# Query and key products from high and low f32r parts, value product by key tiles, and another order ahead of the loop

**Profile.** The page is one execution under the profiler, slowest core; times in us unless marked ns, Lnnn a source line. Parts: engine busy times, 40 slices in busy tenths (PEclk is TensorE's granted clock), DMA queues, the critical chain, the costliest instruction groups (busy, mean ns, idle before and its releaser), DMA issues.

```text
span 2245.1 us, 47093 instructions
## 1 busy us (share of the span) xinstructions
PE 2057.6 (92%) x13206; PEld 1270.0 (57%) x13206; DVE 1678.7 (75%) x2765; ACT 1476.4 (66%) x3375; POOL 1210.9 (54%) x1399
## 2 busy tenths in 40 slices
PE   6899999998999999989999999898999995599888
PEld 2555555555555555655555656565656553366666
DVE  6778787877777878777778787777787872677776
ACT  3677777776767777767777777676776770256554
POOL 1567676766666767666667676666676761000000
PEclk9999999999999999999999999999999997699999
DMA  8577777777777777776777677767676775000000
GB/s 298 139 177 185 175 174 174 177 183 186 178 184 174 172 172 183 178 195 169 187 171 181 164 192 178 192 164 191 164 188 164 192 178 167 0 6 0 5 5 5
DMA packets 152000, 346.06 MB, mean 154 GB/s; under 512 B 38584, under 2 KB 60088, under 8 KB 150720
## 3 DMA queue, kind: packets, MB, share of 16 engines
q1 hardware_dynamic: 151872, 344.92, 62.0%
HBM read 60.34 MB, written 9.70 MB: 31 GB/s over the span
## 4 chain that ended last, share of the span: by engine, by line
PE 59%; DVE 14%; issue 10%; SPq 9%; ACT 4%; DMA 2%; POOL 1%; DVEq 1%; POOLq 0%; ACTq 0%
PE SB L973 15%; PE PVB L986 11%; SPq L317 7%; PE PJ L918 7%; PE PJ L1087 7%; PE SB L1078 4%; DVE MIN L731 4%; PE PJ L922 4%; PE OAC L995 3%; PE PJ L944 3%; PE PJ L936 3%; ACT PR L555 2%; ACT PR L545 2%; DVE Y L715 2%; DVE Z L715 1%
## 5 line engine op out<-in xcount | busy, mean ns | idle before, releaser
L545 ACT ACTIVATE PR<-SB,MIN 128x512 f32<-128x512 f32 x1024 | 695.3, 687 | 462.4 <-DVE MIN L731 461.5
L731 DVE TENSOR_REDUCE MIN<-SB 128x2 f32<-128x1024 f32 x512 | 622.5, 1216 | 314.4 <-PE SB L973 311.7
L426 POOL TENSOR_SCALAR PR<-PR,RC 128x512 f32<-128x512 f32 x770 | 523.7, 693 | 480.7 <-DVE RC L736 480.5
L748 DVE STREAM_TRANSPOSE TR<-PR 128x1024 f32<-128x1024 f32 x514 | 629.7, 1225 | 46.5 <-DMA PT<-TR 34.7
L986 PE MATMUL PVB<-PT,VV 128*64 128x256 f32 x4160 | 510.5, 388 | 24.2 <-DMA PT<-TR 24.1
L986 PEld LDWEIGHTS PVB<-PT,VV 128*64 128x64 f32 x4160 | 280.9, 137 | 231.5 <-issue 122.8
L973 PE MATMUL SB<-KH,QH 64*128 64x512 f32 x1024 | 255.6, 496 | 47.5 <-ACT PR L545 45.9
L918 PE MATMUL PJ<-HTC,WQKV 128*128 128x512 f32 x516 | 257.1, 621 | 13.2 <-DVE F L753 12.4
L973 PEld LDWEIGHTS SB<-KH,QH 64*128 64x128 f32 x1024 | 95.4, 183 | 284.1 <-ACT PR L545 142.5
L570 ACT ACTIVATE PT<-SB,TR 128x512 f32<-128x512 f32 x144 | 101.6, 705 | 163.5 <-PE SB L1078 152.8
L545 ACT ACTIVATION_READ_ACCUMULATOR PR<-SB,MIN 128x1 f32 x1024 | 206.4, 202 | 0.0
(11 more groups left out here) (116 smaller groups left out, 2521.6 us busy)
## 6 DMA issues: line engine op xcount, KB each, us to landing
PT<-TR SPq DMA_DIRECT2D x2064, 128.0 KB, 2.4
KR<-keys_of_positions SPq DMA_DIRECT2D x131, 256.0 KB, 2.7
keys_of_positions<-PT SPq DMA_DIRECT2D x8, 1024.0 KB, 5.6
Y<-H SPq DMA_DIRECT2D x16, 256.0 KB, 2.7
WQKV<-in SPq DMA_DIRECT2D x5, 768.0 KB, 7.6
WQKV<-in SPq DMA_DIRECT2D x5, 576.0 KB, 5.3
TR<-in SPq DMA_DIRECT2D x11, 256.0 KB, 5.4
WO<-in SPq DMA_DIRECT2D x5, 512.0 KB, 5.5
```

Of the source, the lines that this page charges most:

```text
L426: last = nc.gpsimd.tensor_scalar(pr, pr, RC[:, n % 4, h:h + 1], 1.0, ALU.mult, ALU.mult)
L545: nc.scalar.activation(PR[:, n % 4, h, :], SB[n % 2][:, h * 512:h * 512 + 512], ACT.Exp, bias=MIN[:, n % 4, h:h + 1], scale=-1.0, accum_ou ...
L731: v.tensor_reduce(MIN[:, n % 4, :], SB[n % 2][:, :].rearrange("p (h s) -> p h s", h=2), AX_X, ALU.min).then_inc(min_ok, 1)
L748: v.transpose(TR[:, p % 2, :, :, q, :].rearrange("p j a r -> p a j r"), PR[:, n % 4, :, :].rearrange("p h (k j r) -> p (h k) j r", k=KT, r ...
```

**Old kernel.**

| what | value |
|---|---|
| time, median of 3 runs | 2250.31 us (2244.94 to 2270.26) |
| the profiled execution: its time, its span | 2246.93 us, 2245.1 us |
| busy, share of the span | TensorE 92%, VectorE 75%, ScalarE 66%, GpSimd 54% |
| stretch 260 to 1860 us: TensorE, VectorE, ScalarE, GpSimd busy | 1528.7, 1237.3, 1140.5, 1061.6 us of 1600 |
| granted TensorE clock in that stretch | 1.00 |
| chain that ended last: normalising operations at L715 | 2% (Y) and 1% (Z) |
| first scores of the loop; scores of the second pair, in the chain | 68.10 us; 80.32 us |
| ahead of them in the chain: HTC copied; six memsets in the chain (L672 to L681) | 49.3 us; 7.2 us in all |
| L317, a transfer PT<-TR, 128 KB, from issue to landing | median 2.4 us |
| L414, GpSimd TENSOR_TENSOR 128x512, the longest kind of GpSimd work beside the loop | median 1274 ns |

**Task.**

```python
h = layernorm(x) * (1 + ca) + sa                 # x: 4 x 512 x 128
for i in range(4):                               # layers
    q, k, val = split(h @ W_qkv[i], 3)           # 128 -> 3 x 1024, 16 heads of 64
    kr = r @ W_r[i]                              # keys of positions
    AC = einsum('bqhd,bkhd->bhqk', q + u, k)
    BD = einsum('bqhd,khd->bhqk', q + v, kr)
    prob = softmax((AC + BD) / 8)
    vec = einsum('bhqk,bkhd->bqhd', prob, val)
    h = layer_norm(h + vec @ W_o[i], ln1_g[i], ln1_b[i])
    ff = relu(h @ W_ff1[i] + b_ff1[i]) @ W_ff2[i] + b_ff2[i]
    h = layer_norm(ff, ln2_g[i], ln2_b[i])
x = x + ga * h                                   # then the expert branch
```

**Change tried.** The query and key products of the loop are no longer one f32 product each. They are three f32r products with a high and a low part of the weights (WQK) and of the input (HTS): high by high, high by low, low by high. The weights' parts are made ahead: in each item a quarter of the next layer's weights is loaded into F, split by GpSimd and stored to a tensor in DRAM; the last item of a layer loads them. The input's parts are made by ScalarE and GpSimd after the transpose. For the first pair the products stay in f32. The value product goes over key tiles with all 512 queries in one matmul, where it went over two halves of 256 queries; its two calls take two key tiles each, and the first waits for all 16 transfers of the pair. In steps with an f2 fill it comes behind the fill. Y and Z are normalised with another VectorE instruction. Layer norm and feed-forward parameters are loaded among the transfers of the second item of a layer, where they all came behind the first item; and the loop over the items in the transfer queue's program is unrolled. Ahead of the loop, GpSimd does most memsets and the modulation of three of the four sequences, the first product waits for one layer's W_r only, and the key terms are made between the keys of positions. X, WM and CB share memory with VV, KR and KS, and are loaded or made again at the end.

```diff
-    MOVED = 16 * KT * KT // 2
+    MOVED = 16 * KT * KT
...
+    C_AT, K_AT = 22, 25
...
+    SPLIT_AT, LOW_H_AT = 8, 26
+    QUARTER = HD // B
+    KRS_AT = [("kr", i) for i in range(L * PAIRS)]
+    FIRST, FIRST_ON = places(KRS_AT[:C_AT] + [("c", 0)] + KRS_AT[C_AT:K_AT] + [("k", 0), ("q", 0)] + KRS_AT[K_AT:] + [("v", 0)], 0)
...
+        HTS = sb("HTS", [P, 2, S], F32R)
...
-        WQKV = sb("WQKV", [P, QKV])
+        WQK = sb("WQK", [P, 2, 2, HD], F32R)
+        WV = sb("WV", [P, HD])
...
+        X = VV[:, :, :, :].rearrange("p a b c -> p (a b c)")
+        WM = KR[:, :, :].rearrange("p a b -> p (a b)")[:, 0:6 * D]
+        CB = KS[:, :].rearrange("p (b n) -> p b n", b=B)
...
+        RAW = F[:, 0, :].rearrange("p (t n) -> p t n", t=2)
+        PARTS = F[:, 1:3, :].bitcast(F32R)
...
-        mv_in = [[sem(f"mv{i}{half}_in") for half in "ab"] for i in range(2)]
+        mv_in = [sem(f"mv{i}_in") for i in range(2)]
...
             def load_w(l, i):
                 n, m = w_parts[i]
-                sp.dma_start(WQKV[:, :].rearrange("p (t n) -> p t n", t=3)[:, :, n:m],
-                             wqkv_d[l].rearrange("d (t n) -> d t n", t=3)[:, :, n:m]).then_inc(ld_w[i], 16)
+                for part in range(2):
+                    sp.dma_start(WQK[:, part, :, n:m].bitcast(F32), parts_d[l, part, :, :, n:m]).then_inc(ld_w[i], 16)
+                sp.dma_start(WV[:, n:m], wqkv_d[l][:, 2 * HD + n:2 * HD + m]).then_inc(ld_w[i], 16)
...
-                                     ).then_inc(mv_in[p % 2][i // 2], 16)
-            def load_item(l, it, nl, before={}, after={}):
+                                     ).then_inc(mv_in[p % 2], 16)
...
+            def load_raw(nl, it, b):
+                cols = bass.ts(b, QUARTER)
+                sp.dma_start(RAW, wqkv_d[nl][:, 0:2 * HD].rearrange("d (t n) -> d t n", t=2)[:, :, cols]).then_inc(ld_raw, 16)
+            def store_parts(nl, it, b):
+                cols = bass.ts(b, QUARTER)
+                wait_alone(sp, lo_ok, it + 1)
+                for part in range(2):
+                    sp.dma_start(parts_d[nl, part][:, :, cols],
+                                 F[:, 1 + part, :].rearrange("p (t n) -> p t n", t=2)).then_inc(st_w, 16)
...
+                    if p == 0:
+                        load_raw(next_l, it, b)
+                    if p == 2:
+                        store_parts(next_l, it, b)
...
             with sp.Fori(0, L) as l:
-                it = sp.snap(l * B)
-                load_item(l, it, l, {2: lambda: next_wo(l, it)})
-                next_o(l, it)
-                with sp.Fori(1, B - 1) as b:
-                    load_item(l, sp.snap(l * B + b), l)
-                it = sp.snap(l * B + (B - 1))
                 nl = sp.snap((l + 1) & (L - 1))
-                load_item(l, it, nl, after={1: lambda: next_w(nl, it, 0), 4: lambda: next_w(nl, it, 1)})
+                for b in range(B):
+                    it = sp.snap(l * B + b)
+                    if b == 0:
+                        load_item(l, it, b, l, nl, {2: lambda: next_wo(l, it)})
+                    elif b == 1:
+                        load_item(l, it, b, l, nl, after={0: lambda: next_ln(l, it), 1: lambda: load_ff(l)})
+                    elif b < B - 1:
+                        load_item(l, it, b, l, nl)
+                    else:
+                        load_item(l, it, b, nl, nl, after={1: lambda: next_w(nl, it, 0), 4: lambda: next_w(nl, it, 1)})
...
-            nc.gpsimd.memset(tr1[:, S:], 0.0)
+            nc.gpsimd.memset(tr1[:, S + 2 * HD:], 0.0)
+            nc.gpsimd.memset(PR[:, 2:4, :, :].rearrange("p a b c -> p (a b c)"), 0.0)
+            nc.gpsimd.memset(CRP[:, :, :].rearrange("p a b -> p (a b)").bitcast(F32), 0.0)
+            nc.gpsimd.memset(H[:, B * S:(B + 1) * S], 0.0)
+            nc.gpsimd.memset(ONE[:, :].bitcast(F32), 0.0).then_inc(zero_ok, 1)
...
+            def split(it):
+                wait_alone(pool, ld_raw, it * 16 + 16)
+                nc.gpsimd.tensor_copy(PARTS[:, 0, :], F[:, 0, :]).then_inc(hi_ok, 1)
+                wait_alone(pool, hi_ok, it + 1)
+                nc.gpsimd.tensor_tensor(PARTS[:, 1, :], F[:, 0, :], PARTS[:, 0, :].bitcast(F32), ALU.subtract).then_inc(lo_ok, 1)
+            def low_h(signal, value):
+                wait_alone(pool, signal, value)
+                nc.gpsimd.tensor_tensor(HTS[:, 1, :], HTC[:, :], HTS[:, 0, :].bitcast(F32), ALU.subtract).then_inc(hl_ok, 1)
...
+            for t in range(KT, NT):
+                last = nc.gpsimd.tensor_scalar(H[:, t * D:(t + 1) * D], X[:, t * D:(t + 1) * D], MV[:, t, 0:1], RS[:, t:t + 1],
+                                               ALU.subtract, ALU.mult)
+            last.then_inc(hx_ok, 1)
+            pool.wait_ge(hx_ok, 1)
+            for b in range(1, B):
+                last = nc.gpsimd.tensor_tensor(hs[b], hs[b], rows(b, 1), ALU.mult)
+            last.then_inc(hx_ok, 1)
+            pool.wait_ge(hx_ok, 2)
+            for b in range(1, B):
+                last = nc.gpsimd.tensor_tensor(hs[b], hs[b], rows(b, 0), ALU.add)
+            last.then_inc(h2_ok, 1)
...
+                    if n == SPLIT_AT:
+                        split(it)
+                    if n == LOW_H_AT:
+                        _, k, m = BODY["h", 0]
+                        low_h(bank_in[k], on_bank[k] + m)
...
                 elif kind == "h":
-                    nc.scalar.copy(HTC[:, :], bank[:, :]).then_inc(bank_in[k], 1)
+                    nc.scalar.copy(HTC[:, :], bank[:, :])
+                    nc.scalar.copy(HTS[:, 0, :], bank[:, :]).then_inc(bank_in[k], 1)
...
-            v.memset(H[:, B * S:(B + 1) * S], 0.0)
-            v.memset(PR[:, :, :, :].rearrange("p a b c -> p (a b c)"), 0.0)
-            v.memset(SUM[:, :, :], 1.0)
-            v.memset(MIN[:, :, :], 0.0)
-            v.memset(VV[:, 2:4, :, :].rearrange("p a b c -> p (a b c)"), 0.0)
-            v.memset(VEC[:, :, :].rearrange("p a b -> p (a b)"), 0.0)
-            v.memset(CRP[:, :, :].rearrange("p a b -> p (a b)").bitcast(F32), 0.0)
-            v.memset(ONE[:, :].bitcast(F32), 0.0)
-            v.memset(OAC[:, :], 0.0)
-            v.memset(RC[:, :, :], 0.0).then_inc(zero_ok, 1)
...
-                        last = v.tensor_scalar(part, part, MV[:, t, 0:1], RS[:, t:t + 1], ALU.subtract, ALU.mult)
+                        last = v.scalar_tensor_tensor(out=part, in0=part, scalar=MV[:, t, 0:1], in1=RS[:, t:t + 1].to_broadcast([P, D]),
+                                                      op0=ALU.subtract, op1=ALU.mult)
...
-                    for half in range(2):
-                        wait_alone(dve, mv_in[p % 2][half], moves + (p // 2 + 1) * MOVED)
+                    wait_alone(dve, mv_in[p % 2], moves + (p // 2 + 1) * MOVED)
...
                 if kind in ("q", "k"):
-                    c = (0 if kind == "q" else HD) + p % PAIRS * P
-                    ins = mm(bank[:, :], WQKV[:, c:c + P], HTC[:, :], start=True, stop=True)
+                    t, c = int(kind == "k"), slice(p % PAIRS * P, p % PAIRS * P + P)
+                    if table is FIRST:
+                        ins = mm(bank[:, :], RAW0[:, t, c], HTC[:, :], start=True, stop=True)
+                    else:
+                        mm(bank[:, :], WQK[:, 0, t, c], HTS[:, 0, :], start=True, stop=False)
+                        mm(bank[:, :], WQK[:, 0, t, c], HTS[:, 1, :], start=False, stop=False)
+                        ins = mm(bank[:, :], WQK[:, 1, t, c], HTS[:, 0, :], start=False, stop=True)
                 elif kind == "v":
-                    c = 2 * HD + p % PAIRS * P
+                    c = p % PAIRS * P
                     for q in range(KT):
-                        ins = mm(bank[:, q * P:(q + 1) * P], HTC[:, q * P:(q + 1) * P], WQKV[:, c:c + P],
+                        ins = mm(bank[:, q * P:(q + 1) * P], HTC[:, q * P:(q + 1) * P], WV[:, c:c + P],
...
             def values(p, half, pairs, moves):
-                wait_alone(pe, mv_in[p % 2][half], moves + ((p + 2) // 2 + 1) * MOVED)
                 if half == 0:
+                    wait_alone(pe, mv_in[p % 2], moves + ((p + 2) // 2 + 1) * MOVED)
                     wait_alone(pe, vec_in, pairs + (p + 3))
-                for a in range(KT):
+                for a in range(2 * half, 2 * half + 2):
                     for h in range(2):
                         r = slice(h * DH, (h + 1) * DH)
-                        ins = mm(PVB[r, half * 256:half * 256 + 256], VV[:, p % 4, a, r],
-                                 PT[:, p % 2, 2 * half:2 * half + 2, h, a, :], start=(a == 0), stop=(a == KT - 1))
+                        ins = mm(PVB[r, :], VV[:, p % 4, a, r], PT[:, p % 2, :, h, a, :], start=(a == 0), stop=(a == KT - 1))
...
-                    if q >= 2:
+                    if q >= 2 and not sums_first(n):
...
                         if key == ("k", PAIRS):
-                            _, j, c = BODY["h", 0]
-                            pe.wait_ge(bank_in[j], on_bank[j] + c)
```

(127 more changed lines are left out.)

50 lines of the change are left out of this document (18 added, 32 removed).

**Outcome.** Change in run time: +0.88%.

The kernel after takes 2272.7 us (median of 20 runs, 2266.7 to 2277.9), the kernel before 2251.2 us (median of 20 runs): ratio 1.0088, 95% interval 1.0068 to 1.0108. The change costs 21.5 us where 72 us were forecast to be won.

What follows compares the result with a forecast made beforehand. TensorE was taken to set the loop's pace, busy for 92% of the span. Sum: 2250 - 40 (query and key) - 20 (values) - 25 (normalising) - 12 (ahead of the loop) + 25 (transfer wait) = 2178 us, range 2125 to 2225.

Steps and rivals of the forecast that it cites:

- some 0.3 us is lost again: Loop, pairs without other work (five of eight): values wait for all 16 transfers, 0.3 us lost each, 25 us in all.
- 0.1 us of slack: Loop, transfers to values: a pair of 12.2 us leaves about 0.1 us to spare, a shorter pair none.
- Query and key products: Loop, TensorE: three f32r products take 0.81 us against 0.96 us for one f32, 0.15 us less, 256 times: 40 us won.
- Value product by key tiles: Loop, TensorE: value products lose half of their weight loads, 0.15 us per pair, 20 us won.
- Normalising operations: Loop, VectorE: the new form avoids a port that seems shared with GpSimd, 25 us won.
- The part ahead of the loop: Before the loop: 7 us of memsets go and products start sooner, 12 us won.
- The strongest way to the other side: Loop: 16-transfer wait with weight parts' traffic costs 1 us per pair, 128 against 97 us won, about 2281 us; slower: 0.05.

**Why the prediction was wrong, and where it was right.**

The forecast was 2178 us, a gain of 72 us; the kernel took 2272.7 us, 21.5 us more than the 2251.2 us of before (ratio 1.0088, interval 1.0068 to 1.0108).

**The main cause.** The value product waits for all 16 transfers PT<-TR of its pair, where its first half waited for 8, and they land too late. TensorE's idle time before the values rose from 24.2 to 75.8 us. With only the new value product and its wait put into the kernel before, 2253.5 us became 2279.2 us (ratio 1.0114, interval 1.0087 to 1.0140), and with only the wait 2287.2 us (1.0147, interval 1.0115 to 1.0180), of which 12.7 us are two other stalls, without a releaser in the profile. With only 8 of the 16 transfers made, so that they land in time, the new kernel took 2193.5 us and the old one 2228.4 us: the change is then 35 us faster. So the second half of the transfers costs the new kernel some 80 us, and the old one some 27 us. The wait was not taken out of the new kernel cleanly: with the old value product put back there, the idle time before the values fell to 26.3 us, but six stalls without a releaser came up in its place, and the kernel took 2298.1 us.

**The step that failed: "some 0.3 us is lost again" in the plain pairs, 25 us in all.** The forecast counted 10.1 us of issue for the 16 transfers and 2.4 us to the last one's landing, took this to leave 0.1 us of slack in a pair of 12.2 us, and so saw a small loss, the same in five pairs of eight. The mechanism was named, its size and its places weren't. First, the time isn't lost evenly in the plain pairs. Outside the stalls of over 2 us the waits before the values grew by 9 us only, from 16.3 to 25.7 us. The long stalls grew from 7.8 us, in one, to 49.9 us, in nine of 3.5 to 8.6 us. Seven of these are where the queue has something else to do ahead of the 16 transfers: three at a layer's end, where three weight loads take 2.1 us of issue (one load took 0.7 us) and the queue's own program needs 4.3 us to go back to its loop's start, and four in the second item of a layer, with five layer norm loads (2.2 us). The jump back isn't new: the old kernel had it too, with 3.7 to 4.6 us, but its first half of the values waited 0.8 us at most there. I had taken the slack of 0.1 us from a pair in which the queue is free, and had looked at no pair at a layer's end; there the old kernel already waited 1.76 us for the second half. The weight parts have a small share: with the value part alone in the old kernel, the stalls at the layers' ends are 4.8 us, in the new kernel 6.9 to 7.1 us. Second, a stall costs more than itself. After 7.05 us of idle time TensorE was granted 0.50 of its clock for some 4 us, and the values took 3.68 us instead of 1.94. The new kernel's values are busy 519.6 us, and 504.7 us with 8 transfers, when next to nothing stalls. The Trainium skill describes this in "TensorE: Matmul & The Clock Gate", "The HAM clock gate": an idle TensorE falls back to its slow clock; the rows here agree, with 0.50 granted in the stretch behind the stall.

**Query and key products: right in size, but little of it arrives.** Forecast were 0.81 us for three f32r products, 0.15 us below the f32 one. In the chain a pair's six take 1.59 us (0.43 and five times 0.23) where four f32 records took 1.91, so 41 us over 128 pairs, as forecast. With these products alone put back to f32, the new kernel was only 8.5 to 13 us slower. Most of the rest had gone into the wait for the transfers: the idle time before the values fell by 20 us in that run. And even with 8 transfers the loop kept only part of it, because TensorE stood still for 1.6 us in every item near the layer norm's sums, where VectorE had waited for GpSimd; that the new split of the weights on GpSimd is behind this was not tried.

**Value product by key tiles: no gain in TensorE's time.** 0.15 us per pair was forecast from half the weight loads. A call takes 1.94 us in the timeline, as against 1.95 us before: the weight loads had cost it no time before either. Its worth may lie elsewhere. Put into the old kernel together with the wait it was 8 us faster than the wait alone (2279.2 and 2287.2 us, with overlapping intervals), and only the latter has two stalls, 12.7 us in all, without a releaser. Taken out of the new kernel, together with the wait, it made that slower, 2298.1 us, with six such stalls of 5.3 to 6.7 us and 65 packets in an instruction queue where there had been 10. That halving the number of value matmuls is what keeps these stalls away was not tried.

**Normalising operations: wrong.** 25 us were forecast from another form that would avoid a port shared with GpSimd. The new form takes 674 and 725 ns on average where the old one took 624 and 686 ns, with longest values of 1.36 us where there were 1.27 and 1.33 us. The new form was not tried alone. The Trainium skill, "SBUF — State Buffer", "SBUF: two separate sides", says that a VectorE operation with two inputs in SBUF also takes the shared port against a GpSimd operation that reads SBUF, and the new form has two such inputs; by that rule the new form doesn't avoid the port, and the durations agree: 674 and 725 ns are not shorter.

**The part ahead of the loop: right.** 12 us were forecast and 13.1 us measured (the first scores at 54.99 us, before at 68.10 us).

**The order of the parameter loads** is not the cause. Put back as it was, it made the new kernel 9 us slower (2282.1 us, ratio 1.0129, interval 1.0101 to 1.0158).

The sum with what was measured, on the base of 8 transfers in both kernels: 2228.4 - 41 for the products - 13 ahead of the loop is 2174 us; the kernel took 2193.5, and the gap of 1.6 us in each of 16 items, 26 us, more than covers the rest. What separates 2193.5 from 2272.7 us is the second half of the transfers. With all 16 transfers the parts don't simply add up: 26 us for the value part, measured in the old kernel, less 41 and 13 us would still be a gain. The products' 41 us shrink to 8.5 to 13 us, the stalls at the layers' ends are 2 us longer, the output product waits 8.5 us for its weights, and there are the gaps near the layer norm; how the loss divides among these was not measured. The strongest way to the other side that I had named was the transfer wait with the weight parts' traffic, a microsecond in each pair, and 2281 us. Its cause was the right one, and slower deserved far more than the chance of 0.05. That its time is only 8 us off is luck: the idle time rose by 52 us and not by 128, while 45 of the 97 us that it counted as won, 20 for the value product and 25 for the normalising, showed in no run.

**What to carry to other kernels.**

Before counting a faster product as a gain, follow the transfer queue through every kind of round that the loop has, above all those where parameters are loaded and where its program jumps back, and compare when the last transfer lands with when its reader arrives; a slack taken from one quiet round is none. A wait that merges two halves of a stream into one moves the reader's start by half the stream, here 5 us, even if the work behind it is the same. Count a stall of TensorE with the slow clock that follows it, and test a suspected wait by taking its cause out of both kernels, since taking it out of one may bring up another wait.

**What the runs showed of the hardware that was not expected.**

- TensorE can stand still for 5.3 to 6.7 us with no releaser in the profile. This came up when the loop had more TensorE instructions (13462 matmul records in the run against 11382), together with 65 instead of 10 packets in an instruction queue. The number alone doesn't decide: the old kernel with 13206 records had none in its loop, and one edit of waits alone there raised the packets from 11 to 29 and brought two such stalls, of 5.8 and 6.9 us.
- The transfer queue's program needs time of its own where its loop over the layers goes back: 4.3 us without any wait, between the weight loads, issued by 973.0 us, and the next transfer at 977.8 us. It was 3.7 to 4.6 us in the old kernel. There the inner loop, over a body of one item, went back too, and needed 0.3 us.
- After a stall of 7.05 us the granted clock was 0.50 for some 4 us, and 0.75 over the 4 us that followed.
